# Gate layers: output projection, residual and norm placed between the attention's score steps, the variance's root on GpSimd

**Trace summary.** How to read it: one execution, slowest core, us unless ns; L and a number is a source line. 1 busy time by engine, 2 the same in 40 slices (tenths; PEclk the granted TensorE clock), 3 DMA queues, 4 the chain that set the end, 5 groups by cost and what they waited for, 6 DMA issues and landing times. The chain is left out here.

```text
span 3981.1 us, 53450 instructions; the slowest of 8 cores (3961.5 to 3981.1 us)
## 1 busy us (share of the span) xinstructions
PE 3235.1 (81%) x19724; PEld 1398.3 (35%) x19724; DVE 1322.8 (33%) x1894; ACT 1940.5 (49%) x2213; POOL 230.5 (6%) x223
## 2 busy tenths in 40 slices
PE   3999999999774776699996875799966299989883
PEld 1333333333221343244443343344422144444431
DVE  5332233323145724522222725422333320012335
ACT  3899999999950473212112473212222212214455
POOL 1000000000000500000001500000011200000000
PEclk9999999999997967899998977899987699989886
DMA  8000000000004003642134003632133340040015
GB/s 222 10 9 9 1 9 9 9 1 1 1 27 116 18 3 85 148 70 41 28 106 102 18 1 109 140 59 38 43 132 132 129 75 17 33 174 1 1 37 196
DMA packets 73746, 235.04 MB, mean 59 GB/s; under 512 B 10776, under 2 KB 15256, under 8 KB 71704
## 3 DMA queue, kind: packets, MB, share of 16 engines
q1 hardware_dynamic: 57976, 155.34, 11.9%
q0 software_dynamic: 15520, 76.29, 9.9%
HBM read 214.56 MB, written 76.02 MB: 73 GB/s over the span
## 5 line engine op out<-in xcount | busy, mean ns | idle before, releaser
L354 ACT ACTIVATE p_at<-p_ps_s,p_m8v 128x1024 bf16<-128x1024 f32 x1024 | 1030.0, 1310 | 2.1 <-PE p_ps_s L294 1.8
L970 PE MATMUL p_ps<-HT,p_w 128*128 128x512 bf16 (+1 forms) x2816 | 616.0, 381 | 26.1 <-DMA p_w<-f_w 25.7
L294 PE MATMUL p_ps_s<-p_qz,p_kT 64*128 64x512 bf16 x2048 | 402.0, 380 | 71.9 <-ACT p_at L354 38.0
L970 PEld LDWEIGHTS p_ps<-HT,p_w 128*128 128x128 bf16 (+1 forms) x2816 | 273.7, 97 | 367.9 <-issue 38.4
L1009 ACT ACTIVATE p_gball<-p_ps,p_b1v 128x512 bf16<-128x512 f32 (+1 forms) x176 | 120.7, 687 | 484.8 <-PE p_ps L970 484.7
L990 PE MATMUL p_ps<-p_w2sb,p_acts 128*128 128x512 bf16 (+1 forms) x1408 | 336.4, 394 | 3.7 <-DVE p_acts L1053 3.7
L1053 DVE SCALAR_TENSOR_TENSOR p_acts<-p_ps,p_b1v,p_gball 128x512 bf16<-128x512 f32 (+1 forms) x176 | 131.7, 750 | 516.3 <-ACT p_gball L1009 516.3
L294 PEld LDWEIGHTS p_ps_s<-p_qz,p_kT 64*128 64x128 bf16 x2048 | 126.3, 92 | 274.1 <-issue 274.1
L568 PE MATMUL p_ps_qk<-p_wqkv,HT 128*128 128x512 bf16 x512 | 166.4, 409 | 64.9 <-DMA p_wqkv<-f_wqkv 64.9
L990 PEld LDWEIGHTS p_ps<-p_w2sb,p_acts 128*128 128x128 bf16 (+1 forms) x1408 | 138.2, 101 | 196.4 <-issue 62.6
L279 PE MATMUL p_ps_p<-HT,p_w 128*128 128x512 bf16 x512 | 192.3, 395 | 17.5 <-DMA p_w<-l_w_qkv 14.1
(11 more groups left out here) (206 smaller groups left out, 3674.7 us busy)
## 6 DMA issues: line engine op xcount, KB each, us to landing
p_w<-f_w POOLq DMA_DIRECT2D x44, 512.0 KB, 5.1
p_xt<-s_xr SPq DMA_DIRECT2D x32, 512.0 KB, 6.3
p_qf<-s_xr SPq DMA_DIRECT2D x62, 256.0 KB, 4.3
s_xr<-p_sq SPq DMA_DIRECT2D x62, 256.0 KB, 3.5
p_w2sb<-f_w POOLq DMA_DIRECT2D x2, 5632.0 KB, 41.4
p_xt<-x SPq DMA_DIRECT2D x16, 512.0 KB, 4.5
s_xr<-p_xn POOLq DMA_DIRECT2D x16, 512.0 KB, 5.2
s_s<-p_otile SPq DMA_DIRECT2D x16, 512.0 KB, 2.6
```

Of the source, the lines that this page charges most:

```text
L294: m = e.matmul(ps_s[hp][:, i * 512:(i + 1) * 512], kT[b][r:r + 64, kt * 128:(kt + 1) * 128], qz[b][hp][r:r + 64, qc * 512:(qc + 1) * 512], ...
L354: e.activation(at[s % RING][:, hp * 1024:(hp + 1) * 1024], ps_s[hp][:], AF.Exp, bias=m8v[:], scale=float(32 ** -0.5)).then_inc(S["ex"], 1)
L970: m = e.matmul(ps[n % 3][0:sz, h * 512:(h + 1) * 512], wb[:, h * 1024 + k * 128:h * 1024 + k * 128 + sz], hT[k][:, tc * 512:(tc + 1) * 512 ...
```

**Timings so far.**

- time, median of 3 runs: 4003.16 us (3997.05, 4003.16, 4252.13)
- the profiled execution's own time: 3982.68 us
- its span in the trace (slowest core): 3981.1 us
- TensorE matmul: 3235.1 us busy (81%)
- ScalarE: 1940.5 us busy (49%)
- VectorE: 1322.8 us busy (33%)
- GpSimd: 230.5 us busy (6%)

**Task.**

```python
def _layer(x, wqkv, qs, ksc, wo, lg, lb, w1, b1, w2, b2):   # x: 2048 x 1024 per core
    qkv = shift_token(x) @ wqkv                  # 8 heads of 64
    q, k, v = split_heads(qkv)
    q, k = rotary_xpos(l2norm(q) * qs, l2norm(k) * ksc)
    o = local_attention(q, k, v)                 # window 512, looks one window back, causal
    x = x + o @ wo                               # output projection and residual
    h = shift_token(x)                           # second half of the columns one token later
    h = (h - mean(h)) / sqrt(var(h) + 1e-05) * lg + lb
    h = h @ w1 + b1
    a, g = split(h, 2)
    return x + (a * gelu(g)) @ w2 + b2
```

**Patch.** Projection, residual and norm of tiles 0 to 11 move into units 5 to 15 of the attention (one tile per unit, two in unit 15). The projections take turns with the score steps in the two score buffers (`SLOTS`), the transposes of outputs and of normed tiles share the two transpose buffers (`TURNS`). Tiles 12 to 15 stay behind the attention. The root of the variance and its reciprocal become an addition and a power of -0.5 on GpSimd. The loads of x can start when the attention starts. Core of the diff:

```diff
+    WO = {u: [u - 5] if u < 15 else [10, 11] for u in range(5, 16)}
+    WSTEP = (4, 6)
+    SLOTS = []
+    for u in range(16):
+        for i in range(len(kts_of[u])):
+            SLOTS.append(("ex", step0[u] + i))
+            SLOTS += [("xa", t) for k, t in enumerate(WO.get(u, [])) if WSTEP[k] == i]
+    SLOTS += [("xa", t) for t in range(12, NT + 1)]
...
 def gpsimd(e):
+            gp.done(e.memset(mhalf[:], -0.5))
+            for t in range(NT):
+                e.wait_ge(S["var"], t + 1)
+                if t >= 2:
+                    e.wait_ge(S["hb"], t - 1)
+                gp.done(e.tensor_scalar(ve[t % 2][:], mv[t % 2][:, 1:2], 1e-5, None, ALU.add))
+                e.wait_ge(gp.sem, gp.n)
+                e.tensor_tensor(rt[t % 2][:], ve[t % 2][:], mhalf[:], ALU.pow).then_inc(S["rt"], 1)
...
 def tensor(e):
+            def slot(x):
+                k = SLOT[x]
+                if k >= 2:
+                    name, n = SLOTS[k - 2]
+                    e.wait_ge(S[name], n + 1)
+                return ps_s[k % 2]
...
+            for u in range(16):
                 for i in range(n):
                     score(u, i)
                     for a in todo[i * 8 // n:(i + 1) * 8 // n]:
                         values(u - 1, *a)
+                    if i == 2:
+                        if u >= 5 and u % 4 == 1:
+                            turn_o((u - 5) // 2)
+                            turn_o((u - 5) // 2 + 1)
+                        if u >= 7:
+                            turn_h(u - 7)
+                    for k, t in enumerate(WO.get(u, [])):
+                        if i == WSTEP[k]:
+                            project_o(t)
...
 def scalar(e):
-            for t in range(NT):
-                e.wait_ge(S["var"], t + 1)
-                e.activation(rt[t % 2][:], mv[t % 2][:, 1:2], AF.Sqrt, bias=eps5[:]).then_inc(S["rt"], 1)
-                if t >= 3:
-                    evict_h(t - 3)
+                    if i == 2:
+                        if u >= 5 and u % 4 == 1:
+                            evict_o((u - 5) // 2)
+                            evict_o((u - 5) // 2 + 1)
+                        if u >= 7:
+                            evict_h(u - 7)
...
 def vector(e):
+            for u in range(16):
+                if u:
+                    outputs(u - 1, 0)
+                for t in WO.get(u, []):
+                    combine(t)
+                if u:
+                    outputs(u - 1, 1)
+                for t in WO.get(u, []):
+                    normalise(t)
+            outputs(15, 0)
+            outputs(15, 1)
+            for t in range(12, NT):
+                combine(t)
+                if t > 12:
                     normalise(t - 1)
```

More of the change, by code:

```diff
@@ L457, in stage_ffn_attn @@
     step0 = [sum(len(k) for k in kts_of[:u]) for u in range(17)]
+    WO = {u: [u - 5] if u < 15 else [10, 11] for u in range(5, 16)}
[6 more added lines that the diff above has]
+    SLOTS += [("xa", t) for t in range(12, NT + 1)]
+    SLOT = {x: k for k, x in enumerate(SLOTS)}
+    TURNS = []
+    for u in range(16):
+        if u >= 5 and u % 4 == 1:
+            TURNS += [("oe", (u - 5) // 2), ("oe", (u - 5) // 2 + 1)]
+        if u >= 7:
+            TURNS.append(("he", u - 7))
+    TURNS += [("he", 9), ("oe", 6), ("he", 10), ("oe", 7)] + [("he", t) for t in range(11, NT)]
+    TURN = {x: k for k, x in enumerate(TURNS)}
     with ExitStack() as ctx:
@@ L481, in stage_ffn_attn @@
         rt = [M.sb(f"rt{i}", [128, 1]) for i in range(2)]
-        eps24, eps5, shf, mq = [M.sb(n, [128, 1]) for n in ("eps24", "eps5", "shf", "mq")]
+        ve = [M.sb(f"ve{i}", [128, 1]) for i in range(2)]
+        mhalf = M.sb("mhalf", [128, 1])
+        eps24, shf, mq = [M.sb(n, [128, 1]) for n in ("eps24", "shf", "mq")]
         mx = M.sb("mx", [128, 4])
@@ L487, in stage_ffn_attn @@
         tp = [M.ps(f"tp{i}", [128, 1024], BF16) for i in range(2)]
-        ps_s, ps_o, ps_w = ps_qk, ps_v, ps_qk
+        ps_s, ps_o = ps_qk, ps_v
         xt, xa, n1 = qf, sq, t1
@@ L518, in sync @@
                     if t == 0:
-                        e.wait_ge(S["cst"], 7)
+                        e.wait_ge(S["cst"], 6)
                     if t >= 2:
@@ L590, in tensor, with turnbuf @@
             e.wait_ge(S["vs"], NT)
-            e.wait_ge(S["cst"], 6)
+            e.wait_ge(S["cst"], 5)
+            def slot(x):
[4 more added lines that the diff above has]
+                return ps_s[k % 2]
+            def turnbuf(x):
+                k = TURN[x]
+                if k >= 2:
+                    name, n = TURNS[k - 2]
+                    e.wait_ge(S[name], n + 1)
+                return tp[k % 2]
             def score(u, i):
@@ L597, in score @@
                 n, k0, q0 = QN[kt], (w - 1) * 512 + kt * 128, w * 512 + Q0[kt]
-                if s >= 2:
-                    e.wait_ge(S["ex"], s - 1)
+                ps = slot(("ex", s))
                 for h in range(2):
-                    e.matmul(ps_s[s % 2][:, h * 512:h * 512 + n], QK[h * 64:h * 64 + 64, (4 + p) * NTOK + k0:(4 + p) * NTOK + k0 + 128],
+                    e.matmul(ps[:, h * 512:h * 512 + n], QK[h * 64:h * 64 + 64, (4 + p) * NTOK + k0:(4 + p) * NTOK + k0 + 128],
                              QK[h * 64:h * 64 + 64, p * NTOK + q0:p * NTOK + q0 + n], start=True, stop=False,
@@ L605, in score @@
                 for h in range(2):
-                    m = e.matmul(ps_s[s % 2][:, h * 512 + m0:h * 512 + m0 + 128], identb[:],
+                    m = e.matmul(ps[:, h * 512 + m0:h * 512 + m0 + 128], identb[:],
                                  tri[:, 0:128] if kt < 4 else tri[:, 128:256], start=False, stop=True)
@@ L625, in values, with turn_o, turn_h, project_o @@
                     m.then_inc(S["av"], 1)
[L627 to L638, removed]
+            def turn_o(n):
+                w, j = n // 2, n % 2
+                e.wait_ge(S["os"], 2 * (w * 4 + 3) + j + 1)
+                out = turnbuf(("oe", n))
+                for k in range(8):
+                    i, c = j * 2 + k // 4, k % 4
+                    m = e.transpose(out[:, k * 128:(k + 1) * 128], osb[w % 2][:, i * 512 + c * 128:i * 512 + (c + 1) * 128], identb[:])
+                m.then_inc(S["tpo"], 1)
+            def turn_h(t):
+                e.wait_ge(S["hb"], t + 1)
+                out = turnbuf(("he", t))
+                for c in range(ND):
+                    m = e.transpose(out[:, c * 128:(c + 1) * 128], hbt[t % 2][:, c * 128:(c + 1) * 128], identb[:])
+                m.then_inc(S["tph"], 1)
+            def project_o(t):
+                e.wait_ge(S["oe"], t // 2 + 1)
+                ps = slot(("xa", t))
+                for n in range(2):
+                    for c in range(4):
+                        o0 = c * HW + 2 - n + t * 128
+                        m = e.matmul(ps[:, n * 512:(n + 1) * 512], oall[:, o0:o0 + 128],
+                                     wo[:, c * 1024 + n * 512:c * 1024 + (n + 1) * 512], start=(c == 0), stop=(c == 3))
+                m.then_inc(S["wom"], 1)
+            for u in range(16):
                 todo = [(i, h) for i in range(4) for h in range(2)] if u else []
-                n = len(kts_of[u]) if u < 16 else 0
+                n = len(kts_of[u])
                 for i in range(n):
@@ L644, in tensor @@
                         values(u - 1, *a)
[L645 to L661, removed]
@@ L674, in tensor @@
-            e.wait_ge(S["xa"], NT - 1)
+                    if i == 2:
[4 more added lines that the diff above has]
+                            turn_h(u - 7)
+                    if u == 5 and i == WSTEP[0]:
+                        e.wait_ge(S["wol"], 16)
+                    for k, t in enumerate(WO.get(u, [])):
+                        if i == WSTEP[k]:
+                            project_o(t)
@@ L675, in tensor @@
+            for i in range(4):
+                for h in range(2):
+                    values(15, i, h)
+            turn_h(9)
+            turn_o(6)
+            project_o(12)
+            turn_h(10)
+            project_o(13)
+            turn_o(7)
+            turn_h(11)
+            project_o(14)
+            project_o(15)
+            ps = slot(("xa", NT))
             for c in range(4):
-                m = e.matmul(ps_w[0][0:1, 0:512], oall[:, c * HW + NTOK + 1:c * HW + NTOK + 2],
+                m = e.matmul(ps[0:1, 0:512], oall[:, c * HW + NTOK + 1:c * HW + NTOK + 2],
@@ L677, in tensor @@
                              wo[:, c * 1024 + 512:(c + 1) * 1024], start=(c == 0), stop=(c == 3))
             m.then_inc(S["wom"], 1)
-            turn_h(NT - 2)
-            turn_h(NT - 1)
+            for t in range(12, NT):
+                turn_h(t)
         def scalar(e):
-            e.wait_ge(S["cst"], 2)
+            e.wait_ge(S["cst"], 1)
             def evict(t):
@@ L714, in evict_o, with evict_h @@
                 e.copy(oav[:, :, 2 + n * 256:2 + (n + 1) * 256].rearrange("p c (i t) -> p i c t", i=2),
```

(72 more changed lines are left out.)

**Predicted.** VectorE was taken to set the tail's 5.64 us steps, ScalarE and TensorE to fill the attention. Per layer 83 - 37 = 46 us, 92 for both: 4003 - 92 = 3911 us; predicted 3912, range 3872 to 3958.

**After the run.** Change in run time: -2.5%.

| | before | changed |
|---|---|---|
| time, median of 4 runs | 4000.11 us | 3896.75 us |
| the profiled execution's own time | 3982.68 us | 3894.34 us |
| its span (slowest core) | 3981.1 us | 3892.8 us |
| TensorE matmul / ScalarE / VectorE / GpSimd busy | 3235.1 / 1940.5 / 1322.8 / 230.5 us | 3186.0 / 1927.2 / 1321.2 / 261.6 us |

The ratio of the times is 0.9753, 95% interval 0.9714 to 0.9791: about 99 us of 4000 (84 to 114). The engines do nearly the same work as before; it lies elsewhere.

The account below looks back on a forecast made before the run.

Parts of the forecast that it names:

- The tail shrinks by 83 us per layer to 37: Behind each gate layer's attention: 12 of 16 tiles leave, so the 120 us tail falls to about 37 us.
- The attention grows by 37 us per layer: In each gate layer's attention: 12 projections at 2.4 us add 29 us, nine HT copies between exps 8 us.
- VectorE has room and GpSimd's root comes in time: In the attention: VectorE's old load is 4.86 of 30.57 us, a tile's 5.64 fits; root comes during other VectorE work.
- The way to no gain: In the attention: in-order VectorE holds score buffers 5.64 us behind 2.6 us projections; 99 us cost against 83, about 4035 us.
- The net, 46 us per layer and 92 us in all: Both gate layers: 83 us saved in the tail less 37 paid in the attention, 46 per layer, 92 for both.

**Why the prediction was right.**

The prediction was 3912 us, and the kernel took 3897. The main cause of the 99 us is that VectorE's work on 12 of 16 tiles per layer now runs while the exps run. With the tiles put back behind the attention, and the early start of the loads of x and the root on GpSimd kept, the kernel took 3961 us against 3897: about 65 us, two thirds of the gain, hang on the tiles' place.

What follows counts a layer's attention from the table load for the exps to the end of the last exp, and its tail from there to the first issue of the next stage's weights, as medians over 8 cores and both layers. The tail took 106.8 us with all 16 tiles in it and 42.0 with four, so behind the attention a tile costs (106.8 - 42.0) / 12 = 5.4 us. The attention took 106.3 us with no tile in it and 141.2 with twelve, so between the score steps a tile costs (141.2 - 106.3) / 12 = 2.9 us.

The rest of the gain has two sources. The kernel before with nothing but the loads of x begun early took 21 us less (15 by the parts of the layers). The root on GpSimd and the transposes of the outputs, which the change also moved to another step of the unit, make some 10 to 16 us together: 5 us per layer in the tail and 3 in the attention, by the parts.

Point by point:

- **The tail shrinks by 83 us per layer to 37.** Measured 119.2 to 42.0, 77 us. The prediction read the 120 us as 16 steps of 5.64 us, but VectorE's first and third addition there waited 14.64 and 8.78 us for x, a fifth of the tail. It cost little here, because the change removes those waits as well. The 5 us missing in the remainder lie ahead of the first addition behind the attention, which begins 1573.69 - 1558.16 = 15.5 us after the last exp, where the prediction had 5 us for the queued norms and 5 for division, transposes, copies and first projection. Timeline of the changed kernel there:

```profile
1567.44 1.01 PE L680 MATMUL p_tp<-identb,p_osb 128*128 128x128 bf16 x8 [4.50 <-DVE p_osb L868]
...
1568.55 1.01 ACT L771 COPY p_oall<-p_tp 128x1024 bf16<-128x1024 bf16 x1 [4.50 <-PE p_tp L680]
...
1569.81 3.57 PE L697 MATMUL p_ps_qk<-p_wo,p_oall 128*128 128x512 bf16 x8 [1.35 <-ACT p_oall L771]
...
1573.69 1.23 DVE L881 TENSOR_TENSOR p_sq<-p_ps_qk,p_qf 128x1024 f32<-128x1024 f32 x1 [5.69 <-PE p_ps_qk L697]
```

  TensorE stood still for 4.50 us behind two queued norms; the projection that follows takes 3.57 us where it took 1.89 in the attention, in a stretch with a granted clock of 0.64 of full speed. VectorE waits 5.69 us for it.

- **The attention grows by 37 us per layer: 2.4 us for each of 12 projections, 8 us for nine copies.** Measured 109.5 to 141.2, 32 us. The price per tile was near: 2.9 us with its share of the copies against 37/12 = 3.1 (nine copies of 1.0 us are 9 us, and not the 8 of the prediction; 9.1 were measured). The difference is an effect that was not foreseen: the attention itself runs 3 us faster than before, at a granted clock of 0.95 instead of 0.85. With all tiles put back behind the attention it takes 106.3 us at the same 0.95, so this does not come from the projections.

- **VectorE has room and GpSimd's root comes in time.** Right: VectorE is busy 20.27 of 31.00 us, and a root takes 0.22 + 0.57 us on GpSimd; VectorE waited for it once in the attention on core 3, 0.6 us.

- **The way to no gain, each score buffer held for a whole tile's 5.64 us.** It did not happen: the buffer comes back after the addition of 1.23 us, and TensorE waits 1.05 us for it, since the statistics and the norm read the sum, which the addition puts into another buffer.

- **The net, 46 us per layer and 92 us in all.** Attention and tail together took 228.9 us before and 183.1 us changed, 46 us per layer; the times give 99 us for both layers, with an interval (84 to 114) that holds 92. That the sum came out so close is luck: its two errors, 6 us too much saved in the tail and 5 us too much paid in the attention, cancel.

What the prediction undervalued is the root. It counted it as work that GpSimd does in the meantime. In fact the move does not pay without it: with the root alone back on ScalarE the kernel took 3981.5 us, the gain falls from 99 to 12 us, and the early loads alone had given 21. The attention then takes 181.5 us, and a tile between the score steps costs (181.5 - 106.3) / 12 = 6.3 us, more than the 5.4 it costs behind them (5.7 with the root on ScalarE there too). Taken alone each half gives little (30 us for everything but the tiles' move, 12 us for everything but the root's), together they give 99.

The Trainium skill (ScalarE: Activation LUTs, Table sets: the hidden batching unit) says to do all the exps together and then all the roots, as the two need different tables. The traces agree: with exp and root in turns the attention took 181.5 us, without 141.2. The Trainium skill (ScalarE: Activation LUTs, What ACT_TABLE_LOAD costs) gives 1283 ns for a load and about 1380 ns of drain for every switch. The load measures 1.28 us here; of the drain the rows of the kernel with the root back on ScalarE show nothing, as the second load begins 0.03 us behind the root's end and the exp 0.01 us behind the load.

**What to carry to other kernels.**

Work of an engine that idles in a stage is worth moving into that stage if what it takes from that stage's own loop (here 2.9 us of matmul, buffer and copy) is less than what it costs alone (5.4 us); count the price in idle time that the loop's engine gains, not in busy time. Before moving it, look for the one small instruction that would sit on the loop's busiest engine: a root of 0.29 us brought two table loads and a stalled TensorE with it, 6.3 - 2.9 = 3.4 us per tile, and had to leave for another engine first. And split a tail by what ends each idle time before pricing it per tile: beginning the first load earlier was one moved line and gave 7.6 us per layer, while the wait for the third load stayed.

**What the runs showed of the hardware.**

- On GpSimd a power took 0.57 us and an addition 0.22 us, each with 1 element on each of 128 partitions. But 48 of the 256 additions of the changed kernel, three in each tail, took 1.10 us. Each of these began while VectorE was at the first step of a norm, with 1024 elements per partition, and ended 0.07 to 0.08 us behind it; none of the 208 short ones began in such a step. Timeline of the changed kernel (core 3):

```profile
1580.21 1.28 DVE L895 SCALAR_TENSOR_TENSOR p_t<-p_sq,p_mv,p_gbc 128x1024 f32<-128x1024 f32 x1
...
1580.47 1.10 POOL L586 TENSOR_SCALAR p_ve<-p_mv 128x1 f32<-128x1 f32 x1 [2.69 <-DVE p_mv L888]
```

- With sixteen 128x128 transposes per window moved from the end of a unit to behind its third score step, the median granted clock of the attention was 0.95 instead of 0.85, and the attention 3 us shorter. That compares the kernel before with the early loads alone and the changed kernel with all tiles put back; the transposes' place was not run by itself, so it is likely and not shown as the cause. The traces agree with it: at the end of a unit TensorE waits 1.41 us for an exp behind these transposes, and the granted clock falls from full to half about 1.5 us after that wait (core 0, 1484.8 us); behind the third score step it waits 0.86 us. Counted over 8 cores and both layers, the kernel before has 36 such falls in the attention, 32 of them within 8 us of the start of these transposes, and the kernel with the tiles put back has 11.
- With the root back on ScalarE, TensorE waited 2.99 us some ten times in each attention, the granted clock fell from full to half ten times in each, and its median was 0.75. In the changed kernel, with a wait of 1.05 us in place of that one, it fell twice in an attention on average; in the steady units shown, 1497 to 1528 us on core 3, it stayed at 1.00.
